# Bf16 parts of q and k: from partition to partition inside SBUF instead of by way of DRAM

**Profiler page.** The page is one execution under the profiler, slowest core; times in us unless marked ns, Lnnn a source line. Parts: engine busy times, 40 slices in busy tenths (PEclk is TensorE's granted clock), DMA queues, the critical chain, the costliest instruction groups (busy, mean ns, idle before and its releaser), DMA issues. The chain is left out here.

```text
span 1583.5 us, 21598 instructions
## 1 busy us (share of the span) xinstructions
PE 1387.3 (88%) x7738; PEld 781.9 (49%) x7738; DVE 996.3 (63%) x1930; ACT 637.3 (40%) x1354; POOL 407.1 (26%) x424
## 2 busy tenths in 40 slices
PE   4599997989599778976999999999999779878998
PEld 2133334666233356653666666676344346653443
DVE  6588984723678765244889999854444565543444
ACT  4555553422243442221777777643322203224221
POOL 2244442455200024532434433312200001123000
PEclk9599997899799969986999999999999898959999
DMA  4121104211243060130111111120000200020000
GB/s 109 40 75 36 34 11 160 81 28 34 94 120 96 23 240 15 33 129 13 32 31 28 28 28 28 28 78 1 0 1 0 68 9 1 2 70 0 7 7 13
DMA packets 44140, 72.46 MB, mean 46 GB/s; under 512 B 11205, under 2 KB 24102, under 8 KB 43262
## 3 DMA queue, kind: packets, MB, share of 16 engines
q1 hardware_dynamic: 41354, 65.96, 13.7%
q0 software_dynamic: 2688, 5.21, 1.2%
HBM read 48.57 MB, written 14.29 MB: 40 GB/s over the span
## 5 line engine op out<-in xcount | busy, mean ns | idle before, releaser
L1967 ACT ACTIVATE prob<-sc,nmax 128x512 f32<-128x512 f32 (+3 forms) x256 | 131.6, 525 | 13.6 <-DVE nmax L2016 12.9
L2028 DVE TENSOR_SCALAR prob<-prob,inv 128x512 f32<-128x512 f32 (+3 forms) x256 | 125.8, 543 | 3.4
L552 DVE TENSOR_TENSOR su<-sg,pu 128x512 f32<-128x512 f32 x78 | 53.6, 687 | 115.5 <-ACT sg L491 115.5
L2016 DVE TENSOR_REDUCE nmax<-sc 128x2 f32<-128x1024 f32 (+3 forms) x128 | 102.3, 820 | 34.8 <-PE sc L1918 33.5
L2394 ACT ACTIVATE pt<-st 128x512 f32<-128x512 f32 (+1 forms) x192 | 90.2, 522 | 81.1 <-PE st L2305 55.2
L1977 ACT ACTIVATE probT<-tp 128x1024 f32<-128x1024 f32 (+1 forms) x96 | 84.7, 882 | 85.5 <-PE tp L1928 85.5
L427 PE MATMUL po<-hid,Wd 128*128 128x512 f32 x208 | 110.6, 614 | 7.6 <-DVE hid L556 7.6
L416 PE MATMUL pa<-xnT,Wg 128*128 (+1 forms) x208 | 110.3, 612 | 4.8 <-ACT su L479 4.1
L491 ACT ACTIVATE sg<-pa 128x512 f32<-128x512 f32 x78 | 46.6, 597 | 164.2 <-PE pg L420 164.2
L417 PE MATMUL pu<-xnT,Wu 128*128 (+1 forms) x208 | 109.1, 607 | 0.0
L1914 PE MATMUL sc<-kT,qT 64*128 64x128 f32 (+3 forms) x512 | 96.5, 475 | 4.5 <-POOL qT L1997 4.5
(11 more groups left out here) (350 smaller groups left out, 2808.9 us busy)
## 6 DMA issues: line engine op xcount, KB each, us to landing
vb<-v_rows SPq DMA_DIRECT2D x32, 256.0 KB, 5.2
shifted<-plain SPq DMA_DIRECT2D x128, 64.0 KB
outbox<-zeros SPq DMA_DIRECT2D x8, 512.0 KB, 6.0
back<-outbox SPq DMA_DIRECT2D x8, 512.0 KB, 6.5
Wg<-in_ff_wg SPq DMA_DIRECT2D x2, 1792.0 KB
Wu<-in_ff_wu SPq DMA_DIRECT2D x2, 1792.0 KB
Wd<-in_ff_wd SPq DMA_DIRECT2D x2, 1792.0 KB
rows_in<-xn SPq DMA_DIRECT2D x8, 256.0 KB, 4.6
```

Of the source, the lines that this page charges most:

```text
L1967: ins = nc.scalar.activation(prob[:, s % 3, e, at:at + w], sc[:, s % 2, e, at:at + w], ACT.Exp, bias=nmax[:, s % 3, e, i:i + 1], accum_out ...
L2016: ins = nc.vector.tensor_reduce(nmax[:, s % 3, :, i], sc[:, s % 2, :, at:at + w], AX.X, ALU.max, negate=True)
L2028: ins = nc.vector.tensor_scalar(p, p, inv[:, s % 3, e, i:i + 1], None, ALU.mult)
```

**Starting point.**

- median of 3 runs: 1585.14 us (1583.21 to 1586.24)
- the profiled execution: 1585.65 us, span 1583.5 us
- TensorE, VectorE, ScalarE, GpSimd busy, whole span: 88%, 63%, 40%, 26%
- TensorE busy in the stretch 100 to 150 us: 49.81 of 50.00 us, granted clock 1.00
- VectorE, ScalarE busy in that stretch: 45.57 us, 26.76 us
- granted clock at 22 to 40, 40 to 56, 56 to 100 us: 0.85, 0.50, 0.74
- DMA share of the 16 engines at 22 to 40 us: 0.48, 121 GB/s

**Task.**

```python
q = q.reshape(B, T, H, D).transpose(0, 2, 1, 3)      # k, v alike; H = 16, D = 8
logw = -jnp.log1p(decay[:, None, None] * log1p_dist)
scores = jnp.einsum('bhqd,bhkd->bhqk', q, k) * (1.0 / jnp.sqrt(jnp.float32(D)))
scores = scores + (causal[None, :, :] + logw)[None]
att = jax.nn.softmax(scores, axis=-1)
y = jnp.einsum('bhqk,bhkd->bhqd', att, v)
```

**Change tried.** The DRAM tensors `parts_q` and `parts_k` and both transfers through them go. Each of the 24 pieces of a batch (q or k, parity, product of parts) is now one transfer of 64 KB from 64 partitions of `cut2` to 8 partitions of `qs` or `ks`. `cut2` has room for all four batches. VectorE cuts q first and then k, each with its own signal. For batch 0, SyncE issues 18 of the 24 transfers and ScalarE's queue 6, behind ScalarE's copy of V of batch 1. For a later batch nb SyncE issues 14 behind the maxima of group 4(nb-1)+1 and 10 behind those of group 4(nb-1)+2. TensorE waits once a batch, for all 24; before, it waited once for each half batch, and the loads of batch nb stood behind groups 4(nb-1) to 4(nb-1)+3, four, eight, four and eight of them.

```diff
-PER_LOAD = 2 * 2 * len(RUNS) * 16
-PER_STORE = 2 * 2 * 16
+PER_LOAD = 2 * 2 * len(CUTS) * 16
+LOADS = ((0, 0, 0), (0, 0, 1), (0, 0, 2), (0, 1, 0), (0, 1, 1), (0, 1, 2), (1, 0, 1), (1, 0, 0), (1, 0, 2), (1, 1, 0), (1, 1, 1), (1, 1, 2))
...
+def place_part(queue, done, b, e, i, run, stacked, cut2):
     first, many = RUNS[run]
...
+    base = 64 * e + first * A_HD
+    for n in range(many):
+        part = (n, run)[i]
+        rows = slice(base + n * A_HD, base + (n + 1) * A_HD)
+        queue.dma_start(stacked[rows, b % 2, :, :],
+                        cut2[64 * e:64 * e + 64, b, i, part, :]).then_inc(done.sem, 16)
...
-            send_parts(0)
-            send_parts(1)
-            sp.wait_ge(cut_stored[0].sem, cut_stored[0].at(PER_STORE))
-            for half in range(2):
+            sp.wait_ge(q_cut.sem, q_cut.at(1))
+            for e in range(2):
                 for run in range(len(RUNS)):
-                    load_half(0, half, run)
+                    place(0, e, 0, run)
+            sp.wait_ge(parts_cut.sem, parts_cut.at(1))
+            for run in range(len(RUNS)):
+                place(0, 0, 1, run)
             for g in range(GROUPS):
                 send_maxima(g)
                 nb, step = g // GPB + 1, g % GPB
                 if nb < B:
                     if step == 0:
-                        sp.wait_ge(cut_stored[nb % 2].sem, cut_stored[nb % 2].at(PER_STORE * (nb // 2 + 1)))
-                    if step % 2 == 0 and nb >= 2:
-                        free = (nb - 2) * A_PAIRS + (step // 2 + 1) * A_PAIRS // 2
-                        sp.wait_ge(crossed.sem, crossed.at(6 * free))
-                    for run in ((0,), (1, 2))[step % 2]:
-                        load_half(nb, step // 2, run)
-                if g in (2, 3):
-                    send_parts(g)
+                        sp.wait_ge(parts_cut.sem, parts_cut.at(nb + 1))
+                    if step == 1 and nb >= 2:
+                        sp.wait_ge(crossed.sem, crossed.at(6 * A_PAIRS * (nb - 1)))
+                    for e, i, run in ((), LOADS[0:7], LOADS[7:], ())[step]:
+                        place(nb, e, i, run)
...
                 if u == 0:
-                    half, first = divmod(p % A_PAIRS, A_PAIRS // 2)
-                    if first == 0:
-                        pe.wait_ge(loaded[half].sem, loaded[half].at(PER_LOAD * (batch(p) + 1)))
+                    if p % A_PAIRS == 0:
+                        pe.wait_ge(loaded[batch(p) % 2].sem, loaded[batch(p) % 2].at(PER_LOAD * (batch(p) // 2 + 1)))
...
+                if b == 1:
+                    act.wait_ge(parts_cut.sem, parts_cut.at(1))
+                    for run in range(len(RUNS)):
+                        place_part(nc.scalar, loaded[0], 0, 1, 1, run, ks, cut2)
...
-                if b >= 2:
-                    dve.wait_ge(cut_stored[b % 2].sem, cut_stored[b % 2].at(PER_STORE * (b // 2)))
-                c = cut2[:, b % 2, :, :, :]
-                split3(own, nc, qk[:, b % 2, :, :], rest2[:, :, :], c[:, :, 0, :], c[:, :, 1, :], c[:, :, 2, :]).then_inc(parts_cut.sem, 1)
+                for i, done in enumerate((q_cut, parts_cut)):
+                    c = cut2[:, b, i, :, :]
+                    split3(own, nc, qk[:, b % 2, i, :], rest2[:, i, :], c[:, 0, :], c[:, 1, :], c[:, 2, :]).then_inc(done.sem, 1)
```

More of the change, by code:

```diff
@@ L2102 @@
 KEY_AT = (0, T, 2 * T, 2 * T - P)
-def load_parts(sp, done, b, run, qs, ks, parts_q, parts_k, lo=0, hi=A_PAIRS):
+def place_part(queue, done, b, e, i, run, stacked, cut2):
     first, many = RUNS[run]
[L2108 to L2113, removed]
+    base = 64 * e + first * A_HD
[4 more added lines that the diff above has]
+                        cut2[64 * e:64 * e + 64, b, i, part, :]).then_inc(done.sem, 16)
 def divide(own, nc, y, d):
@@ L2119, in divide, with decay_heads @@
     nc.vector.tensor_tensor(y, y, d, ALU.mult)
-def decay_heads(nc, S, xnT, w, drow, softplus, V, qs, ks, parts_q, parts_k, log_dist, keep, weight, Y, C, ident):
+def decay_heads(nc, S, xnT, w, drow, softplus, V, qs, ks, log_dist, keep, weight, Y, C, ident):
     with ExitStack() as ctx:
@@ L2130, in decay_heads @@
         qk, rest2 = room.sb("qk", [P, 2, 2, T]), room.sb("rest2", [P, 2, T])
-        cut2 = room.sb("cut2", [P, 2, 2, 3, T], BF16)
+        cut2 = room.sb("cut2", [P, B, 2, 3, T], BF16)
         nmax, rest = room.sb("nmax", [P, 2, 2, 2, TPB]), room.sb("rest", [P, 2, 2, TPB])
@@ L2140, in decay_heads @@
         tok = sc[:, 1, 0, :].rearrange("p (n j r) -> p n j r", n=TPB, j=4)
-        (qk_ready, qk_copied, parts_cut, vg_ready, vg_copied, expd0) = (
-            S[k] for k in ("qk_ready", "qk_copied", "made", "vg_ready", "vg_copied", "expd"))
-        cut_stored = S["cut_stored0"], S["cut_stored1"]
+        (qk_ready, qk_copied, parts_cut, q_cut, vg_ready, vg_copied, expd0) = (
+            S[k] for k in ("qk_ready", "qk_copied", "made", "cut_stored0", "vg_ready", "vg_copied", "expd"))
         (scored, maxed, cut_ready, turned, rows_copied, rows_sent, crossed, expd, weighed, weighed2, valued, o_copied,
@@ L2186, in send_maxima, with place @@
                                      rows[src:src + 8, :]).then_inc(rows_sent.sem, 16)
[L2188 to L2197, removed]
-            send_parts(0)
-            send_parts(1)
-            sp.wait_ge(cut_stored[0].sem, cut_stored[0].at(PER_STORE))
-            for half in range(2):
+            def place(b, e, i, run):
+                place_part(sp, loaded[b % 2], b, e, i, run, (qs, ks)[i], cut2)
+            sp.wait_ge(q_cut.sem, q_cut.at(1))
+            for e in range(2):
                 for run in range(len(RUNS)):
-                    load_half(0, half, run)
+                    place(0, e, 0, run)
+            sp.wait_ge(parts_cut.sem, parts_cut.at(1))
+            for run in range(len(RUNS)):
+                place(0, 0, 1, run)
             for g in range(GROUPS):
@@ L2489, in _ @@
                 dve.wait_ge(qk_copied.sem, qk_copied.at(b + 1))
-                if b >= 2:
-                    dve.wait_ge(cut_stored[b % 2].sem, cut_stored[b % 2].at(PER_STORE * (b // 2)))
-                c = cut2[:, b % 2, :, :, :]
-                split3(own, nc, qk[:, b % 2, :, :], rest2[:, :, :], c[:, :, 0, :], c[:, :, 1, :], c[:, :, 2, :]).then_inc(parts_cut.sem, 1)
+                for i, done in enumerate((q_cut, parts_cut)):
+                    c = cut2[:, b, i, :, :]
+                    split3(own, nc, qk[:, b % 2, i, :], rest2[:, i, :], c[:, 0, :], c[:, 1, :], c[:, 2, :]).then_inc(done.sem, 1)
+                dve.wait_ge(q_cut.sem, q_cut.at(b + 1))
                 dve.wait_ge(parts_cut.sem, parts_cut.at(b + 1))
@@ L2547, in _ @@
             own.close()
-    for s in (qk_ready, qk_copied, parts_cut, vg_ready, vg_copied):
+    for s in (qk_ready, qk_copied, parts_cut, q_cut, vg_ready, vg_copied):
         s.passed(B)
-    for half in cut_stored:
-        half.passed(PER_STORE * (B // 2))
     for half in loaded:
-        half.passed(PER_LOAD * B)
+        half.passed(PER_LOAD * (B // 2))
     for s, n in ((expd0, 4), (scored, 3 * PAIRS), (maxed, 3 * PAIRS), (cut_ready, GROUPS), (turned, GROUPS), (rows_copied, GROUPS),
@@ L2566, in attention_decay @@
         Y, wo = room.sb("Y", [P, NT, P]), room.sb("wo", [P, 1, P])
-        parts_q, parts_k = (nc.dram_tensor(n, (B, 2, 3, A_HD, A_PAIRS * T), BF16, kind="Internal").ap() for n in ("parts_q", "parts_k"))
         big, padded = S["big"], S["wpad"]
@@ L2599, in attention_decay @@
                 c.passed(32 if b == 0 else 16)
-            decay_heads(nc, S, xnT, w, drow, softplus, V, qs, ks, parts_q, parts_k, log_dist, keep, weight, Y, C, ident)
+            decay_heads(nc, S, xnT, w, drow, softplus, V, qs, ks, log_dist, keep, weight, Y, C, ident)
         return RowProjection(nc, S, X, Y, wo, ident)
```

**Estimate beforehand.** The prediction took TensorE to bound the first attention's main loop. From 1585.1 us it took off 1.4 at the entry and added 18.6 for stalls at three later batches: about 1602 us, range 1592 to 1611.

**Effect.** Change in run time: +2.7%.

The kernel after takes 1627.95 us (median of 4 runs, 1625.6 to 1630.04), against 1585.14 us before: a ratio of 1.0274, with a 95% interval from 1.0259 to 1.029. It is 43 us slower.

The account below looks back on a forecast made before the run.

Parts of the forecast that it names:

- TensorE is the limit, and a stall is paid in full: First attention's main loop: TensorE is busy 49.81 of 50 us, so a wait there is paid in full.
- The last 10 transfers come too late, at each of three batches: Later batches: transfers issued behind group 4nb-2 are needed by the next step but one; TensorE stalls about 6.2 us each.
- the step that failed: Stall per later batch: 4.05 + 5.5 + 2.4 - 5.8, about 6.2 us.
- sends of the maxima: Later batches: six sends take 4.05 us from the start of a step, ahead of the last 10 transfers.
- ten issues: Later batches: the last 10 transfers take 5.5 us to issue, at about 0.55 us each.
- the landing of the last piece: Later batches: landing takes perhaps 2.4 us, as 192 KB took 3.4.
- First scores of the loop at 37 us, 8 us early: Loop entry: SyncE starts at about 24.5 us; 24 issues on two queues let first scores start near 37 us.
- Little of an early start reaches the loop, 1.4 us: Entry: decay tables and mask hold VectorE until 67.31; six ScalarE issues delay the tables about 1 us; gain 1.4 us.
- The clock may fall in the idle stretches: Idle stretches may lower the granted clock, 0.50 in the entry wait; counted only in the upper range.
- 18.6 for the stalls: Later batches: TensorE stalls of about 6.2 us at each of three batches, 18.6 us added in all.

**Why the prediction was right on the direction and wrong on the size.**

The prediction said 1602 us (1592 to 1611), slower; it came to 1627.95 us, where the kernel before takes 1585.14.

The main cause of the outcome is that each of the three later batches needs all 24 of its pieces (the transfers of 64 KB that carry its parts of q and k) at its first pair of heads, and the last 10 are issued behind the row maxima that SyncE sends one step before that. TensorE, which the loop keeps busy 49.81 of 50 us, stands still each time: the three steps that wait add 36.4 us. This was shown by taking it out: with the transfers made quick but the order kept the kernel took 1614.0 us, and with the same quick transfers issued earlier 1587.08 us. It was also shown in the kernel before: through DRAM, with the loads issued as late, a single wait for the whole batch gave 1623.67 us, and the wait by halves with the same order of issue 1584.84 us (7.7 us of the difference are lost at the entry, where the single wait acts too). A piece of the new kind holds all eight pairs, so it can't be waited for by halves.

The second cause is that the transfers are slow: 66 GB/s, as each writes 8 neighbouring partitions. With 8 partitions 6 apart, the same packets went at 144 GB/s with no more of the engines' time, and the kernel took 1614.0 instead of 1627.95 us. So 14 us went with the slow transfers and a further 27 with the late issue, taken out in this order; slow transfers issued early were not run, so how the 43 us divide between the two is not fixed.

Point by point:

- **TensorE is the limit, and a stall is paid in full.** Right. The three long steps add 36.4 us, and no step behind them makes up for it: the last scores of the first pass start 46.0 us later than before.
- **The last 10 transfers come too late, at each of three batches.** Right as a mechanism. Its size was the step that failed: 6.2 us a batch were forecast (sends of the maxima, ten issues and the landing of the last piece, less a step), and 11.4, 12.5 and 12.5 were measured. Of the 12.5 us of the second of them, the landing of the last piece took 6.0 us where 2.4 were put down; the ten issues 6.5 where 5.5 were, at 0.66 us each and not 0.55; and the sends of the maxima began 1.6 us late, behind 14 issues of 0.66 us, a term that was left out. The landing time was taken from a store of 192 KB to DRAM that landed in 3.4 us. A transfer of a third of the size was thought to be quicker, but it ends in 8 neighbouring partitions and stands behind others that do so too. With the rows 6 apart and nothing else changed, the last piece of this batch landed in 1.7 us, and the stall was 8.2 us.
- **First scores of the loop at 37 us, 8 us early.** Wrong in the kernel after: they start at 49.59, 4.7 us later than before. The sum was made of issue times (24 issues on two queues) and had no term for the rate of the transfers: 24 pieces of 64 KB need 25.5 us from first issue to first score, about 62 GB/s. With the rows 6 apart they did start at 38.08.
- **Little of an early start reaches the loop, 1.4 us.** The reasoning was right and the size too kind. With first scores at 38.08 us, VectorE still resumed at 67.31 us, as before: ScalarE issues six transfers in 4.93 us, its decay tables end 2.0 us later and not 1 (56.37 instead of 54.35 us), and the first maxima wait for them. In the kernel after there was no early start, and the entry costs 4.75 us where 1.4 were to be gained.
- **The clock may fall in the idle stretches.** Right, but it was left to the range and not to the sum: the granted clock was 0.68 in the 15 us of a stall and 0.86 in the 15 us after it, where both had 1.00 before. The step behind each stall, at 0.66 to 0.71, took 1.5 to 1.7 us more, some 5 us in all.

So 18.6 for the stalls less 1.4 at the entry became 36.4 for the stalls, 5 for the clock and 4.75 at the entry, less 2.9 regained behind the last of these scores.

Two statements of the Trainium skill bear on the second cause. The Trainium skill's page SBUF — State Buffer, section Door 1: The DMA port swizzle, says that the rate of a DMA depends on how many of 16 SBUF ports its partitions reach, and that four neighbouring partitions share a port. By that page of the Trainium skill 8 neighbours, starting at a multiple of 8, reach 2 ports of about 27 GB/s, an estimate of 54 GB/s for one transfer; 8 partitions 6 apart reach 6 or 7 ports, by where they start. The traces agree in kind: 66 GB/s with two queues at work, and 144 with the rows spread. The Trainium skill's page DMA: Bandwidth & Descriptors, section Why a DMA increments its semaphore by 16 and not by 1, says that a transfer uses the largest number of engines, up to 16, that divides the slowest dimension of both sides; that is 8 for 64 to 8 partitions, and 16 for 64 to 16. The traces agree: the packets of both queues took 57% of 16 engines' time with 8 neighbouring destination partitions and 49% with 8 spread ones, and 108.6% with 16 neighbouring ones, in a kernel that fills the same rows with misplaced values. More engines alone brought nothing over 8 spread partitions in rate (140 against 144 GB/s).

What stays open: the mechanism inside the write side was not looked at beyond the choice of partitions. Nor was it followed up why, with the late order and the single wait put into the kernel before, the scores started 4.2 to 5.3 us after the last issue of a load through DRAM, where 2.5 were expected.

**What to carry to other kernels.**

When a transfer is reshaped, ask at which instruction its whole content is first needed: pieces that span all the work of a batch move every deadline to the batch's first item, and an engine without slack pays for each late piece. Give the transfers a rate as well as an issue time, and look at how many different partitions each of them writes; spreading its rows over the partitions cost nothing here, where the order of the rows is free, as in a sum over them. Look also for short transfers that others wait for behind a row of large ones in the same queue: here the maxima were sent 1.6 us late behind 14 issues. Moving them to another queue was not tried.

**What the runs showed of the hardware that was not expected.**

- The same 1 KB packets from 64 partitions to 8 went at 66 GB/s (57% of 16 engines' time, both queues together) into 8 neighbouring partitions and at 144 GB/s (49%) into 8 partitions 6 apart.
- Into 16 neighbouring partitions they went at 140 GB/s with all 16 engines' time taken (108.6% by the sum of both queues), into 16 partitions 3 apart at 148 GB/s with 56% of it: here a full DMA share was in part time in which packets were held up.
- One issue of such a transfer took 0.66 us on SyncE's queue (6 in 3.95 us) and 0.82 us on ScalarE's (6 in 4.93 us), and ScalarE did nothing else meanwhile.
